# A two-layer decoder on one Trainium2 core: residual sums moved into matmul accumulation, groups unrolled, other order in the attention prologues

## The chip, the core and the metric

The kernel runs on one core of a Trainium2 chip, written in Bass by hand: each engine has its own program, and the programs meet at semaphores. TensorE multiplies (its results go to PSUM, 8 banks of 128 x 512 float32), VectorE, ScalarE and GpSimd work on the results, and SyncE issues most of the DMAs. The metric is the device time of one execution in microseconds, as the median of several; less is better. The names L12 and so on are lines of the kernel before.

## What is computed

Six residual steps on x (16 sequences of 128 tokens, 128 features), each followed by a layer norm. Cut to what matters:

```python
x = ln(x + attn0(x))    # rmsnorm, mamba, + xn, rmsnorm, then a mixture of 8 experts (top 2)
x = ln(x + xattn0(x, ctx))   # "x": 16 heads, keys = 128 own tokens and 77 of the context
x = ln(x + ffn0(x))     # "f": attention over 128 tokens, gated by a router, then @ Wp.T + bp
x = ln(x + attn1(x))    # second mamba: y @ W_out
x = ln(x + xattn1(x, ctx))   # "r": rotary attention over the 77 context tokens, masked
x = ln(x + ffn1(x))     # 8 experts, top 2, with a capacity

def ln(x):              # over the 128 features
    m = mean(x); return (x - m) / sqrt(var(x) + 1e-5)
# inside attn0:  xm = rmsnorm(mamba(xn) + xn)
# inside ffn0:   out = h * gate;  return out @ Wp.T + bp      (h: heads joined)
```

A layer norm needs the centred sum of x and the branch. Centring is linear: the centred sum is the centred x plus the centred branch, and a branch whose last weight matrix has centred columns comes out centred.

## The kernel before

**Layout.** Features lie on the 128 partitions, tokens along the free dimension. Four sequences make a group (`TOK` = 512 columns, one PSUM bank), and there are `GROUPS` = 4. All steps but the last run group by group in a loop over the groups (`Fori`, one on each of TensorE, ScalarE, VectorE and GpSimd; L687, L1011, L1344, L308), whose waits count with the loop's register. The experts of the last step follow behind, the first group straight and three in a loop of their own (L768).

**Order inside a group**, written out by hand on every engine: first mamba (16 states in turn, L463), norm 1, experts of the first step, norm 2, attention x, norm 3, attention f, norms 6 and 4, second mamba, norm 5, attention r. Norm 6 is the last norm of the group before, done beside the gates of f. The preparation of the next group's first mamba is spread over the second mamba and attention r (`ahead_...`).

**Mamba.** For each state VectorE multiplies a row spread by TensorE (L436) into the drive (L1176) and scans (L1181); GpSimd multiplies the scan by C (L326); TensorE adds the products up in banks 4 and 5 (L424). At the end VectorE gates the sum (L1187), and TensorE projects it with `out_w` (L489) into bank 4. The residual is added by VectorE into `res` (L1349 with xn, L1462 with x3).

**A norm** (`norm`, L342 on TensorE, L1071 on VectorE): for norms 2 to 6 TensorE multiplies `res` by the centring matrix (L348, bank `CENTRE`), ScalarE squares it (L783), TensorE averages the squares over the features (L351), ScalarE takes logarithm and exponent (L793, L795), and VectorE multiplies (L1078). Norm 1 is not centred.

**An attention** (`attend`, L561, L964, L1228): for each sequence j and block of keys p, `scores` fills banks 0 to 3 (L577), VectorE takes the maximum over the keys (`top`, L1235) and splits the maxima (`split_tops`, L1248), TensorE turns them (`turn_tops`, L586, bank 0), ScalarE copies them (L970). Then TensorE forms the scores again, turned, less the maximum (`batch`, L599 and L603, banks 4 to 6), ScalarE takes exponents (L984), TensorE multiplies with the values (L622, bank 7), turns the product (L632), VectorE divides by the sum (L1256, L1259), and the heads are turned back (`back`, L639, bank 0). Attention x has two blocks of keys (128 and 77), f one of 128, r one of 77. `stay_awake` issues small products whose result nobody reads.

**Around them.** For x, q, k and v are formed in banks 0, 1 and 3 (L700 to L702) and ScalarE masks q four times (L1026). In f, TensorE projects the heads with `fp` (L725, bank 4), VectorE copies that, multiplies by the spread gates (L1439) and adds bias and x2 (L1440).

## Time and profile before

| | us |
|---|---|
| median of three timed runs | 1891.45 |
| lowest and highest of them | 1890.18 and 1898.0 |
| the profiled execution | 1895.15 |
| its span from first to last record | 1893.4 |
| TensorE busy in it | 1564.0 |
| VectorE, ScalarE, GpSimd busy | 961.8, 876.1, 375.1 |

The mean granted clock of TensorE was 0.962 of full speed. The page lists busy times, and the chain of work that ended last: followed back from the last instruction, at each step to what released it. "issue" is time in which an engine waited for nothing that the profile shows. A timeline row gives start, duration, engine and line, and in brackets how long the engine was idle before it and what ended that. In TensorE's rows a float32 product counts as two instructions (two passes), and a row of several passes ends with the last one's results: a pass of 512 columns follows the one before it after 0.43 us.

### The profile page before, as it was taken

How to read it: one execution, taken by the hardware profiler on the slowest of the kernel's cores; microseconds unless marked ns; L12 is line 12 of the kernel's file. 1: busy time of each engine (PE TensorE's matmuls, PEld its weight loads, DVE VectorE, ACT ScalarE, POOL GpSimd, SP SyncE). 2: the span in 40 equal slices, each digit the busy share in tenths (PEclk: the TensorE clock that was granted, in tenths of full speed). 3: DMA queues.
4: the chain of work that ended last, by engine and by line, in shares of the span. 5: the costliest groups of instructions: out<-in, count | busy, mean ns of one | idle time of the engine just before them, and what ended most of it. 6: DMA issues, size and time to landing. Idle time of an engine off the chain costs nothing.

```text
span 1893.4 us, 23988 instructions
## 1 busy us (share of the span) xinstructions
PE 1564.0 (83%) x8524; PEld 701.5 (37%) x8556; DVE 961.8 (51%) x1355; ACT 876.1 (46%) x1460; POOL 375.1 (20%) x166
## 2 busy tenths in 40 slices
PE   3789887797798786877987878878888788899998
PEld 1234443242344332332443423324444234444343
DVE  4943336857634349567343486594334784322222
ACT  4633435545444356454333464453343644344544
POOL 0800001805300007235000054180000270000000
PEclk8999989999999999999999989899998999899999
DMA  4000000000000000000000000000200000000000
GB/s 176 6 1 0 2 1 1 1 5 7 0 1 2 1 1 0 5 8 0 1 1 1 1 0 4 3 6 1 89 2 1 1 0 1 0 1 6 6 0 11
DMA packets 3122, 16.75 MB, mean 9 GB/s; under 512 B 465, under 2 KB 977, under 8 KB 2257
## 3 DMA queue, kind: packets, MB, share of 16 engines
q1 hardware_dynamic: 2704, 10.90, 1.6%
q0 software_dynamic: 288, 4.19, 0.5%
q8 instruction: 73, 1.20, 0.3%
q14 instruction: 57, 0.46, 0.1%
HBM read 14.05 MB, written 1.05 MB: 8 GB/s over the span
## 4 chain that ended last, share of the span: by engine, by line
PE 58%; DVE 18%; issue 9%; POOL 7%; ACT 7%; DMA 0%; another core or an unknown queue 0%; DVEq 0%; POOLq 0%; ACTq 0%; SPq 0%
PE ps L506 12%; PE ps L523 11%; POOL arena L326 6%; PE ps L599 5%; DVE arena L1181 4%; PE ps L577 4%; PE ps L622 4%; PE ps L424 3%; DVE mx L1235 3%; DVE ps L1176 2%; PE ps L603 2%; PE ps L339 1%; POOL driven L314 1%; PE ps L351 1%; PE ps L632 1%
## 5 line engine op out<-in xcount | busy, mean ns | idle before, releaser
L949 ACT ACTIVATE arena<-ps 128x512 f32<-128x512 f32 x256 | 152.2, 597 | 274.4 <-PE ps L523 274.3
L506 PE MATMUL ps<-arena,moe_out 128*128 128x512 f32 x512 | 265.4, 600 | 15.8 <-ACT arena L949 15.8
L424 PE MATMUL ps<-arena,pw 128*128 128x512 f32 x512 | 242.3, 596 | 13.0 <-POOL arena L326 12.9
L1181 DVE TENSOR_TENSOR_SCAN arena<-dA,ps 128x1024 f32<-128x1024 f32 x96 | 219.5, 2287 | 17.9 <-DVE ps L1176 16.2
L314 POOL TENSOR_TENSOR driven<-shared,b_sb 128x1024 f32<-128x1024 f32 x16 | 37.6, 2353 | 880.1 <-DVE shared L1159 880.1
L984 ACT ACTIVATE arena<-ps 128x512 f32<-128x512 f32 (+1 forms) x256 | 136.6, 593 | 147.8 <-PE ps L603 64.6
L1217 DVE TENSOR_TENSOR arena<-ps,arena 128x512 f32<-128x512 f32 x64 | 44.3, 692 | 306.7 <-ACT arena L941 266.6
L1235 DVE TENSOR_REDUCE mx<-ps 128x16 f32<-128x2048 f32 (+1 forms) x64 | 119.5, 1867 | 135.2 <-PE ps L577 135.2
L326 POOL TENSOR_TENSOR arena<-arena,sq 128x1024 f32<-128x1024 f32 x64 | 150.8, 2356 | 56.1 <-PE ps L424 31.3
L326 POOL TENSOR_TENSOR arena<-arena,rs 128x1024 f32<-128x1024 f32 x64 | 150.5, 2352 | 15.9 <-DVE arena L1181 15.0
L506 PEld LDWEIGHTS ps<-arena,moe_out 128*128 128x128 f32 x512 | 97.4, 192 | 142.7 <-issue 127.4
L424 PEld LDWEIGHTS ps<-arena,pw 128*128 128x128 f32 x512 | 95.6, 190 | 108.1 <-issue 76.3
L523 PE MATMUL ps<-x,moe_in 128*128 (+1 forms) x256 | 133.3, 605 | 0.0
L523 PE MATMUL ps<-even_result,moe_in 128*128 128x512 f32 x256 | 132.0, 600 | 0.0
L448 PE MATMUL ps<-bcs,sel 96*128 96x512 bf16 x160 | 64.6, 414 | 78.9 <-DVE ps L1176 27.9
L599 PE MATMUL ps<-shared 32*128 32x512 f32 (+1 forms) x512 | 126.4, 637 | 3.2 <-ACT arena L984 3.2
L339 PE MATMUL ps<-ident 128*128 128x512 bf16 x430 | 115.6, 403 | 0.0
L436 PE MATMUL ps<-bcs,sel 96*128 96x512 bf16 x192 | 60.3, 397 | 53.6 <-DVE arena L1181 33.0
L577 PE MATMUL ps<-shared 32*128 32x77 f32 (+1 forms) x2048 | 79.0, 294 | 20.1 <-DVE shared L1402 9.2
L915 ACT ACTIVATE dA<-rb,a_neg 128x508 f32<-128x508 f32 x96 | 63.9, 712 | 63.1 <-DVE arena L1181 57.2
L915 ACT ACTIVATE dA<-shared,a_neg 128x508 f32<-128x508 f32 x96 | 63.9, 712 | 60.6 <-DVE arena L1181 58.7
L622 PE MATMUL ps<-arena,vp 77*32 77x128 f32 (+1 forms) x2048 | 72.2, 284 | 19.6 <-ACT arena L984 19.6
(313 smaller groups left out, 2115.8 us busy)
## 6 DMA issues: line engine op xcount, KB each, us to landing
pw<-params SPq DMA_DIRECT2D x1, 2169.0 KB, 13.3
moe_in<-w_in POOLq DMA_DIRECT2D x1, 2048.0 KB, 7.9
moe_out<-w_out POOLq DMA_DIRECT2D x1, 2048.0 KB, 12.0
moe_in<-w_in SPq DMA_DIRECT2D x1, 2048.0 KB, 9.2
moe_out<-w_out SPq DMA_DIRECT2D x1, 2048.0 KB, 13.7
x_in<-x_t SPq DMA_DIRECT2D x5, 256.0 KB, 3.1
out<-even_result SPq DMA_DIRECT2D x4, 256.0 KB, 2.3
sel<-selectors SPq DMA_DIRECT2D x1, 768.0 KB, 8.7
```

The lines of the kernel that those rows point to most:

```text
L326: pool.tensor_tensor(hc[:, n % 2, :, :], hs[:, n % 2, :, :], c_sb[n % 2][:, :].unsqueeze(1).broadcast_to([128, HALF, TOK]), ALU.mult).then ...
L339: pe.matmul(ps[:, bank, :], ident16[:, :], ident16[:, :].unsqueeze(1).broadcast_to([128, 4, L]), start=True, stop=True)
L424: mm = pe.matmul(ps[:, 4 + h, :], ident, seed[:, h, :] if n < 0 else hc[:, n % 2, h, :], start=(n < 0), stop=(n == NS - 1))
L506: mm = pe.matmul(ps[:, 2 + e % 2, :], moe_out[:, e, f, :], gelu[:, i % 4, :], start=(f == 0), stop=(f == SLICES - 1))
L523: pe.matmul(ps[:, i % 2, :], moe_in[:, e, f * 128:(f + 1) * 128], src, start=True, stop=True).then_inc(S("up"), 1)
L577: mm = pe.matmul(ps[:, r, i * keys:(i + 1) * keys], qm[quad(r), i, j * L:(j + 1) * L], kt[quad(r), j, at:at + keys], start=(a != "r"), sto ...
L599: pe.matmul(ps[0:keys, 4 + (k + u) % 3, :], kt[quad(r), j, at:at + keys], qm[quad(r), :, j * L:(j + 1) * L], start=True, stop=False)
L622: mm = pe.matmul(ps[quad(r), 7, i * L:(i + 1) * L], vp[0:keys, n, j, 4 * r + i, :], pt[0:keys, 4 * b + r, i * L:(i + 1) * L], start=(b == ...
L949: act.activation(gelu[:, i % 4, :], ps[:, i % 2, :], ACT.Gelu).then_inc(S("gelu"), 1)
L984: act.activation(pt[0:keys, u, :], ps[0:keys, 4 + k % 3, :], ACT.Exp, scale=scale).then_inc(S("exp"), 1)
L1181: dve.tensor_tensor_scan(hs[:, n % 2, :, :].rearrange("p h t -> p (h t)"), decays.rearrange("p h t -> p (h t)"), drive.rearrange("p h t -> ...
L1235: dve.tensor_reduce(mx[:, p, :].rearrange("p (r i) -> p r i", r=4), ps[:, 0:4, 0:4 * keys].rearrange("p r (i t) -> p r i t", i=4), AX.X, A ...
```

## The change

- The loops over the groups on four engines become straight code. The loop of the last step's experts and that of SyncE stay.
- First mamba: ahead of the wait for the gated sum, TensorE multiplies xn by the identity into bank 6, and the projection is added there. The sum of VectorE goes; square and norm read bank 6.
- Second mamba: TensorE multiplies x3 by the centring matrix into bank 0 ahead of the same wait, and the projection with centred weights is added there. The sum on VectorE and the centring product of norm 5 go.
- f: two products (x2, and the bias spread over the columns, each by the centring matrix) go to bank 3 ahead of the last `back`. VectorE adds that bank to the gated projection, whose weights are centred. The centring product of norm 4 goes; its square and norm read `res`.
- `centre_weights` on VectorE centres `out_w1` and `fp` once, between experts of the first group.
- Attention x: q, k and v in banks 4, 5 and 6; 2 fillers, not 6; the first scores wait for k, and for each masked q apart; the second block's go to banks 4 to 7; no fillers behind either.
- f and r: 6 fillers behind the first scores, not 9. In all three `scores(1, 0)` stands ahead of `turn_tops(0)`, whose result goes to bank 7.

```diff
@@ -234,6 +234,8 @@
         block = ctx.enter_context(nc.Block())
         DRIVE, C_BANK = (0, 2), (6, 7)
+        OUT_BANK = (6, 0)
+        TOP_BANK = (7, 0, 0, 0)
         POOL_STATES = (1, 5, 9, 13)
@@ -262,10 +264,13 @@
                 return LAST
             return g * 6 + ORDER.index(i) if i < 7 else LAST + 1 + g
+
+        CENTRED = (2, 3, 6, 5)
+
         def centred_before(i, g):
             if g is END:
-                return GROUPS * 5
-            return g * 5 + ORDER.index(i) - 1 if i < 7 else GROUPS * 5 + 1 + g
+                return GROUPS * 4
+            return g * 4 + CENTRED.index(i) if i < 7 else GROUPS * 4 + 1 + g
@@ -344,9 +349,10 @@
                 nth = norms_before(i, g)
                 if gate:
                     gate()
+                if src is not None:
+                    pe.matmul(ps[:, CENTRE[i], :], W("center"), src, start=True, stop=True).then_inc(S("centred"), 1)
                 if i >= 2:
-                    pe.matmul(ps[:, CENTRE[i], :], W("center"), src, start=True, stop=True).then_inc(S("centred"), 1)
-                    stay_awake(4, 2)
+                    stay_awake(7 if i == 4 else 4, 2)
                 pe.wait_ge(S("squared"), nth + 1)
                 pe.matmul(ps[:, MEAN[i], :], W("mean"), sq[:, :], start=True, stop=True).then_inc(S("var"), 1)
                 if more:
@@ -484,11 +490,18 @@
+
+                bank = OUT_BANK[l]
+                if l == 0:
+                    pe.matmul(ps[:, bank, :], ident, xn[:, :], start=True, stop=False)
+                else:
+                    pe.wait_ge(S("weights_centred"), 2)
+                    pe.matmul(ps[:, bank, :], W("center"), x3[:, :], start=True, stop=False)
                 pe.wait_ge(S("gated"), turn + 1)
                 for h in range(HALF):
-                    mm = pe.matmul(ps[:, 4, :], W(f"out_w{l}")[:, h * D:(h + 1) * D], seed[:, h, :],
-                                   start=(h == 0), stop=(h == HALF - 1))
-                mm.then_inc(S("mamba_out"), 1)
+                    mm = pe.matmul(ps[:, bank, :], W(f"out_w{l}")[:, h * D:(h + 1) * D], seed[:, h, :],
+                                   start=False, stop=(h == HALF - 1))
+                mm.then_inc(S("res1" if l == 0 else "centred"), 1)
                 if l == 1:
                     values(ctx_in[:, :], "ctx_used", 5, W("rv"), CTX)
@@ -564,17 +577,23 @@
                 def scores(j, p):
+
                     n, at, keys = blocks[p]
-                    if j or p:
+                    first = 4 if j == 0 and p else 0
+                    if j == 1 and p == 0:
+                        pe.wait_ge(S("maxed"), blocks_before(a, g) + 1)
+                    elif j:
                         pe.wait_ge(S("maxed"), blocks_before(a, g) + j * len(blocks) + p)
-                    if j and p == 0:
+                    if j > 1 and p == 0:
                         pe.wait_ge(S("tops_copied"), nth(a, g) + j)
                     if a == "r":
                         for r in range(4):
                             pe.matmul(ps[:, r, 0:4 * CTX], ident16[:, :], mask_rows[:, :, :], start=True, stop=False)
                     for i in range(4):
+                        if a == "x" and j == 0 and p == 0:
+                            pe.wait_ge(S("q_masked_x"), g * 4 + i + 1)
                         for r in range(4):
-                            mm = pe.matmul(ps[:, r, i * keys:(i + 1) * keys], qm[quad(r), i, j * L:(j + 1) * L],
+                            mm = pe.matmul(ps[:, first + r, i * keys:(i + 1) * keys], qm[quad(r), i, j * L:(j + 1) * L],
                                            kt[quad(r), j, at:at + keys], start=(a != "r"),
                                            stop=(a != "r" or i == 3))
                     mm.then_inc(S("scores"), 1)
@@ -583,7 +602,7 @@
-                        mm = pe.matmul(ps[:, 0, i * L:(i + 1) * L], tops[:, i, :], ident16[:, :], start=True, stop=True)
+                        mm = pe.matmul(ps[:, TOP_BANK[j], i * L:(i + 1) * L], tops[:, i, :], ident16[:, :], start=True, stop=True)
                     mm.then_inc(S("tops_turned"), 1)
@@ -639,11 +658,14 @@
-                    scores(0, p)
-                    stay_awake(4, 9 if p == 0 else 6)
+                scores(0, 0)
+                if len(blocks) == 2:
+                    pe.wait_ge(S("qkv_x"), g + 1)
+                    scores(0, 1)
+                else:
+                    stay_awake(4, 6)
+                scores(1, 0)
                 turn_tops(0)
-                scores(1, 0)
@@ -668,6 +690,8 @@
                 if a == "f":
                     pe.matmul(ps[:, CENTRE[6], :], W("center"), res6[:, :], start=True,
                               stop=True).then_inc(S("centred"), 1)
+                    pe.matmul(ps[:, 3, :], W("center"), x2[:, :], start=True, stop=False)
+                    pe.matmul(ps[:, 3, :], W("center"), W("fbp").to_broadcast([128, TOK]), start=False, stop=True)
                 else:
@@ -684,7 +708,7 @@
-            with pe.Fori(0, GROUPS) as g:
+            for g in range(GROUPS):
@@ -697,12 +721,11 @@
-                pe.matmul(ps[:, 0, :], W("xq"), x1[:, :], start=True, stop=True).then_inc(S("q_mm_x"), 1)
-                pe.matmul(ps[:, 1, :], W("xk"), x1[:, :], start=True, stop=True).then_inc(S("k_mm_x"), 1)
-                values(x1[:, :], "v_mm_x", 3, W("xv"), L)
-                stay_awake(5, 6)
-                pe.wait_ge(S("qkv_x"), g + 1)
-                pe.wait_ge(S("q_masked_x"), g * 4 + 4)
+                pe.matmul(ps[:, 4, :], W("xq"), x1[:, :], start=True, stop=True).then_inc(S("q_mm_x"), 1)
+                pe.matmul(ps[:, 5, :], W("xk"), x1[:, :], start=True, stop=True).then_inc(S("k_mm_x"), 1)
+                values(x1[:, :], "v_mm_x", 6, W("xv"), L)
+                stay_awake(7, 2)
+                pe.wait_ge(S("kt_x"), g + 1)
@@ -722,6 +745,7 @@
                 pe.matmul(ps[:, MEAN[6], :], W("mean"), sq[:, :], start=True, stop=True).then_inc(S("var"), 1)
+                pe.wait_ge(S("weights_centred"), 2)
                 pe.matmul(ps[:, 4, :], W("fp"), hT[:, :], start=True, stop=True).then_inc(S("proj_f"), 1)
@@ -730,11 +754,11 @@
                 stay_awake(7, 6)
-                norm(4, g, res[:, :], lambda: pe.wait_ge(S("res4"), g + 1))
+                norm(4, g, None, None)
...
-                norm(5, g, res[:, :], lambda: pe.wait_ge(S("res5"), g + 1), lambda: ahead_dt(g + 2))
+                norm(5, g, None, None, lambda: ahead_dt(g + 2))
@@ -774,12 +798,15 @@
-                if i >= 2:
+                if i == 1:
+                    act.wait_ge(S("res1"), g + 1)
+                    src = ps[:, OUT_BANK[0], :]
+                elif i == 4:
+                    act.wait_ge(S("res4"), g + 1)
+                    src = res[:, :]
+                else:
                     act.wait_ge(S("centred"), centred_before(i, g) + 1)
                     src = ps[:, CENTRE[i], :]
-                else:
-                    act.wait_ge(S("res1"), g + 1)
-                    src = res[:, :]
                 act.activation(sq[:, :], src, ACT.Square).then_inc(S("squared"), 1)
@@ -1023,7 +1050,7 @@
-                    act.activation(qm[:, i, :], ps[:, 0, :], ACT.Identity, bias=bqm[:, i:i + 1],
+                    act.activation(qm[:, i, :], ps[:, 4, :], ACT.Identity, bias=bqm[:, i:i + 1],
                                    scale=W("head_mask")[:, i:i + 1]).then_inc(S("q_masked_x"), 1)
@@ -1072,7 +1099,7 @@
                     guard(i, g)
-                if i >= 2:
+                if src is None:
@@ -1231,9 +1258,12 @@
+                    if j == 1 and p == 0:
+                        dve.wait_ge(S("tops"), nth(a, g) + 1)
                     dve.wait_ge(S("scores"), blocks_before(a, g) + j * len(blocks) + p + 1)
                     dve.tensor_reduce(mx[:, p, :].rearrange("p (r i) -> p r i", r=4),
-                                      ps[:, 0:4, 0:4 * keys].rearrange("p r (i t) -> p r i t", i=4),
+                                      ps[:, first:first + 4, 0:4 * keys].rearrange("p r (i t) -> p r i t", i=4),
                                       AX.X, ALU.max).then_inc(S("maxed"), 1)
@@ -1292,6 +1322,17 @@
+
+            weights = Chain(dve, S("dve_weights"))
+
+            def centre_weights(name):
+
+                w = W(name).rearrange("p (h d) -> p h d", d=D)
+                mean = tmp[:, 0:w.shape[1]]
+                weights.link(dve.tensor_reduce(mean, w, AX.X, ALU.add))
+                weights.link(dve.tensor_scalar(mean, mean, -1.0 / D, None, ALU.mult))
+                dve.tensor_tensor(w, w, mean.unsqueeze(2).broadcast_to([128, w.shape[1], D]),
+                                  ALU.add).then_inc(S("weights_centred"), 1)
@@ -1341,15 +1382,13 @@
-            with dve.Fori(0, GROUPS) as g:
+            for g in range(GROUPS):
                 c = Chain(dve, S("dve_order"), g * DVE_LINKS)
                 mamba(0, g, c)
                 ahead_guard(g + 2)
-                dve.wait_ge(S("mamba_out"), g * 2 + 1)
-                dve.tensor_tensor(res[:, :], ps[:, 4, :], xn[:, :], ALU.add).then_inc(S("res1"), 1)
                 dve.wait_ge(S("res1"), g + 1)
                 ahead_norm(g + 2)
-                norm(1, g, res[:, :], xm[:, :], "n1")
+                norm(1, g, ps[:, OUT_BANK[0], :], xm[:, :], "n1")
@@ -1380,14 +1419,18 @@
+                    elif g == 0 and e == CONV:
+                        centre_weights("out_w1")
+                    elif g == 0 and e == CONV + 1:
+                        centre_weights("fp")
                 experts(0, g, c, qf[:, :], between=tap)
                 norm(2, g, None, x1[:, :], "n2")
                 dve.wait_ge(S("k_mm_x"), g * 2 + 2)
-                dve.tensor_scalar(kt[:, :, 0:L], seqs(ps[:, 1, :]), W("xbk"), None, ALU.add)
+                dve.tensor_scalar(kt[:, :, 0:L], seqs(ps[:, 5, :]), W("xbk"), None, ALU.add).then_inc(S("kt_x"), 1)
                 dve.wait_ge(S("v_mm_x"), g * 2 + 2)
-                value(3, L, 0, "xbv").then_inc(S("qkv_x"), 1)
+                value(6, L, 0, "xbv").then_inc(S("qkv_x"), 1)
@@ -1437,9 +1480,8 @@
-                dve.scalar_tensor_tensor(res[:, :], qt[:, :], W("fbp"), x2[:, :], ALU.add,
-                                         ALU.add).then_inc(S("res4"), 1)
-                norm(4, g, None, x3[:, :], "n4")
+                dve.tensor_tensor(res[:, :], qt[:, :], ps[:, 3, :], ALU.add).then_inc(S("res4"), 1)
+                norm(4, g, res[:, :], x3[:, :], "n4")
@@ -1458,8 +1500,6 @@
-                dve.wait_ge(S("mamba_out"), g * 2 + 2)
-                dve.tensor_tensor(res[:, :], ps[:, 4, :], x3[:, :], ALU.add).then_inc(S("res5"), 1)
                 dve.wait_ge(S("ctx_used"), g + 1)
```

The loops of ScalarE and GpSimd change in the same way as the two shown, and `copy_tops` reads `TOP_BANK[j]`.

What this makes of the order, at three places. TensorE, start of attention x in the kernel before, from the q product on (`pw` holds all weights, `odd_result` is x1, `shared` holds q, k and others):

```order
L700 MATMUL ps<-odd_result,pw 128x512 [waits n2]
L701 MATMUL ps<-odd_result,pw 128x512
L557 MATMUL ps<-pw,odd_result 128x128 x4
L339 MATMUL ps<-ident16 128x512 x6
L705 ISA [waits qkv_x]
L577 MATMUL ps<-shared 128x128 [waits q_masked_x]
L577 MATMUL ps<-shared 128x128 x15
L339 MATMUL ps<-ident16 128x512 x9
L569 ISA
L577 MATMUL ps<-shared 128x77 [waits maxed]
L577 MATMUL ps<-shared 128x77 x15
L339 MATMUL ps<-ident16 128x512 x6
```

And in the changed kernel, from the third quarter of the first scores on (L596 is L577 of before, L605 is L586, L618 is L599):

```order
L596 MATMUL ps<-shared 128x128 [waits q_masked_x]
L596 MATMUL ps<-shared 128x128 x3
L596 MATMUL ps<-shared 128x128 [waits q_masked_x]
L596 MATMUL ps<-shared 128x128 x3
L596 MATMUL ps<-shared 128x77 [waits qkv_x]
L596 MATMUL ps<-shared 128x77 x15
L596 MATMUL ps<-shared 128x128 [waits maxed]
L596 MATMUL ps<-shared 128x128 x15
L605 MATMUL ps<-ident16,tops 128x128 [waits tops]
L605 MATMUL ps<-ident16,tops 128x128 x3
L618 MATMUL ps<-shared 128x512 [waits tops_copied]
```

The scores are split by the masked copies, no filler stands between the blocks, and sequence 1's scores stand ahead of the turned maxima.

TensorE, end of a group in the kernel before: the projection of r, then the loop's end.

```order
L639 MATMUL ps<-pw,shared 128x128 [waits normed]
L746 MATMUL ps<-shared,pw 128x512 [waits head_r]
L687 REGISTER_ALU
L687 COMPARE_AND_BRANCH
L749 MATMUL ps<-res6,pw 128x512 [waits res6]
```

The same place in the changed kernel, between the first two groups (`bcs0` and `sel` spread the rows of the first mamba):

```order
L658 MATMUL ps<-pw,shared 128x128 [waits normed]
L770 MATMUL ps<-shared,pw 128x512 [waits head_r]
L442 MATMUL ps<-bcs0,sel 128x512 [waits bc_split0]
L442 MATMUL ps<-bcs0,sel 128x512
L454 MATMUL ps<-bcs0,sel 128x512
L454 MATMUL ps<-bcs0,sel 128x512 [waits dbu,dtu0]
```

The next group's first rows follow the projection with no branch between.

TensorE, end of attention f in the kernel before (`res6` is the residual for norm 6):

```order
L632 MATMUL ps<-pw,shared 128x128 x3
L669 MATMUL ps<-res6,pw 128x512
L639 MATMUL ps<-pw,shared 128x128 [waits normed]
L720 MATMUL ps<-pw,shared 128x17 [waits head_f]
L720 MATMUL ps<-pw,shared 128x17 x3
```

And in the changed kernel (`even_result` is x2):

```order
L651 MATMUL ps<-pw,shared 128x128 x3
L691 MATMUL ps<-res6,pw 128x512
L693 MATMUL ps<-even_result,pw 128x512
L694 MATMUL ps<-pw 128x512
L658 MATMUL ps<-pw,shared 128x128 [waits normed]
L743 MATMUL ps<-pw,shared 128x17 [waits head_f]
```

Two products of 512 columns now stand between the last turned product and the last turn back.

## Rows read from the trace of the kernel before

**Rows 1.** the page: engine table (busy us, share, instructions), and the chain by engine:

```profile
PE 1564.0 (83%) x8524; PEld 701.5 (37%) x8556; DVE 961.8 (51%) x1355; ACT 876.1 (46%) x1460; POOL 375.1 (20%) x166
...
PE 58%; DVE 18%; issue 9%; POOL 7%; ACT 7%; DMA 0%; another core or an unknown queue 0%; DVEq 0%; POOLq 0%; ACTq 0%; SPq 0%
```

**Rows 2.** waits: engine line <- releaser: us in total, times, longest; one DMA queue:

```profile
DVE arena L1217 <- ACT arena L941: 266.6, 53, 10.4
...
DVE arena L1181 <- DVE ps L1176: 16.2, 85, 0.2
...
PE ps L436 <- issue: 7.8, 3, 2.7
...
ACT dA L915 <- issue: 5.9, 3, 2.0
...
PE ps L603 <- issue: 5.1, 32, 0.2
...
q8 instruction: 73, 1.20, 0.3%
```

**Rows 3.** timeline at a loop's end (start us, us, engine line, operation, idle before):

```profile
826.11 0.75 DVE L1484 SCALAR_TENSOR_TENSOR res<-ps,pw,even_result 128x512 f32<-128x512 f32 x1 [1.29 <-PE ps L746]
...
829.64 1.23 DVE L1176 TENSOR_TENSOR ps<-ps,ab 128x1024 f32<-128x1024 f32 x1 [2.78 <-PE ps L436]
...
831.76 3.62 PE L424 MATMUL ps<-yacc,pw 128*128 128x512 f32 x4
```

**Rows 4.** timeline of TensorE, prologue of the cross-attention x:

```profile
587.24 1.17 PE L577 MATMUL ps<-shared 32*128 32x128 f32 x32 [0.78 <-ACT top_rows L970]
...
588.21 1.06 PE L599 MATMUL ps<-shared 32*128 32x512 f32 x6
...
590.82 1.13 PE L577 MATMUL ps<-shared 32*128 32x77 f32 x32 [0.80 <-DVE mx L1235]
```

**Rows 5.** timeline of ScalarE and VectorE, same stretch:

```profile
576.13 2.78 ACT L1026 ACTIVATE shared<-ps,bqm,pw 128x512 f32<-128x512 f32 x4 [1.94 <-PE ps L700]
...
580.31 2.29 DVE L1235 TENSOR_REDUCE mx<-ps 128x16 f32<-128x2048 f32 x1 [1.54 <-PE ps L577]
...
583.86 1.44 DVE L1235 TENSOR_REDUCE mx<-ps 128x16 f32<-128x1232 f32 x1 [1.25 <-PE ps L577]
```

**Rows 6.** timeline of TensorE, prologue of attention f:

```profile
650.48 0.40 PE L586 MATMUL ps<-ident,tops 128*128 128x128 bf16 x4 [0.87 <-DVE tops L1249]
...
652.62 1.06 PE L599 MATMUL ps<-shared 32*128 32x512 f32 x6
...
655.84 0.40 PE L586 MATMUL ps<-ident,tops 128*128 128x128 bf16 x4 [1.41 <-DVE tops L1249]
```

**Rows 7.** timeline of TensorE, prologue of attention r:

```profile
794.95 1.03 PE L599 MATMUL ps<-shared 32*77 32x512 f32 x6
```

**Rows 8.** timeline of TensorE and VectorE, end of the first mamba:

```profile
499.49 1.98 PE L489 MATMUL ps<-yacc,pw 128*128 128x512 f32 x4 [0.46 <-DVE yacc L1187]
...
501.51 0.69 DVE L1349 TENSOR_TENSOR res<-ps,xn 128x512 f32<-128x512 f32 x1 [1.48 <-PE ps L489]
```

**Rows 9.** timeline of TensorE, end of the second mamba:

```profile
774.59 1.98 PE L489 MATMUL ps<-shared,pw 128*128 128x512 f32 x4 [0.28 <-DVE shared L1187]
...
779.17 1.12 PE L351 MATMUL ps<-sq,pw 128*128 128x512 f32 x2 [0.26 <-ACT sq L783]
```

**Rows 10.** timeline of TensorE, end of attention f and head of its norm:

```profile
680.34 0.31 PE L639 MATMUL ps<-pw,shared 128*128 128x128 f32 x1
...
688.23 1.13 PE L348 MATMUL ps<-res,pw 128*128 128x512 f32 x2 [0.45 <-DVE res L1440]
```

**Rows 11.** TensorE in stretches: us, busy (instructions), granted clock, DMA share, GB/s:

```profile
582.00:586.00 4.00, 2.82 (x40) 1.00 0.00 0
...
654.00:658.00 4.00, 2.59 (x25) 1.00 0.00 0
...
658.00:662.00 4.00, 4.00 (x66) 0.57 0.00 0
```

8 lines of the change are left out of this document (4 added, 4 removed).

## The prediction

> **What bounds the kernel now.** I read the engine table and the chain first [rows 1]. TensorE is busy 83% of the span, but only 58% of the chain that ended last is TensorE. The rest is hand-overs, so the kernel is bound by its dependent steps in the attention prologues, the norms and the loop ends, where TensorE waits. Next came the waits by cause [rows 2]: TensorE sat 7.8 us before L436 three times, with nothing that released it, and ScalarE 5.9 us before L915 three times. These are the three jumps back of the loop over the groups. Then I read the timelines of one group (the second, 441 to 826 us; the others repeat it) at each place that the diff touches [rows 3 to 10], and at last the granted clock there [rows 11]. The sum is made against the profiled execution, 1895.15 us with a span of 1893.4 us; the median of the three timed runs is 1891.45 us, 3.7 us less.
>
> **Loops unrolled.** Between two groups TensorE ends L746 at 826.0 and starts the next L436 at 828.7. VectorE has L1484 done at 826.86 and needs L436 for its first product, which it starts at 829.64 after 2.78 us idle [rows 3]. Without the jump L436 follows L746 directly and ends before 826.6, so that L1484 is late next: the product starts at about 826.9, 2.7 us earlier. ScalarE's own jump (2.0 us) ends sooner and is hidden either way. Three boundaries give 8.1. The same gap lets TensorE's clock fall: L424 right after it takes 3.62 us for four passes [rows 3], where the same shape takes 1.98 at full clock [rows 8], 1.64 us more. In one of the boundaries this passes on about 0.8 to VectorE; in the others the scans cover it. I take **-8.9**. The mambas themselves hold VectorE's gap of 0.19 us between product and scan, 85 times, 16.2 us [rows 2]. The loop's waits on registers become waits on constants, but the three waits stand, so I take 0 of it and keep -16 as the other end, and it is a rival.
>
> **Cross-attention prologue (x).** Before, the scores of sequence 0 wait until all four masked copies of q are there (ScalarE, 576.13 to 578.91), and the first maximum starts at 580.31 [rows 5]. The second block's scores wait for that maximum, because both use banks 0 to 3 (their own maximum is at 583.86); sequence 1's scores (587.24) come behind the turned maxima and their copy; the first exponent products (L599) start at 588.21, and the second block of sequence 1 at 590.82 [rows 4]. Now the copies are waited for one by one. The first three quarters of the scores run at 578.0 to 578.85 and the last after 578.95, so the maximum starts at 579.4: 0.9 earlier. The second block goes to banks 4 to 7 beside the first maximum, so both maxima (2.29 and 1.44) run back to back until 583.15: 1.2 more. Sequence 1's scores run under the second maximum. Three small steps of VectorE (0.7) make them ready for the turn at 583.85, then come the turn (0.41), the copy (0.61) and L599, at 585.0: 3.2 earlier. Sequence 1's maximum starts at 583.9 and ends at 586.15, so the next block no longer waits for it, only for the products before it: 3.9 earlier in all, once the exponents (3.2 earlier) have made room in the banks. From there the rounds pass VectorE, TensorE and ScalarE in turn with no outside event, so the shift stays to the end of the stage. **-3.9 x 4 = -15.6**.
>
> **f and r prologues.** Sequence 1's scores now stand ahead of the turned maxima. In f the turn waits for them (end 651.15; maxima ready at 650.43, turn before at 650.48), so L599 gains only 0.5 (652.62 to 652.1). But sequence 1's maximum starts at 651.15 and no longer at 652.88, and the next turn, which waited 1.41 us until 655.84, comes at 654.1 [rows 6]. **-1.7 x 4 = -6.8**. In r the maximum takes 1.44, and the next turn does not wait for it; only the copy's wait is hidden, L599 at 794.95 [rows 7] moves to 794.55. **-0.4 x 4 = -1.6**.
>
> **Residual of the first mamba.** xn is added by a product with the identity ahead of the projection. VectorE's sum (0.69, 501.51) leaves the path [rows 8]. The two new passes (0.43 each) start at 498.87 behind L360, and only 0.62 us were free before L489 at 499.49, so L489 starts 0.24 later and, being in a stream, ends 0.14 later. The square reads PSUM. Net **-0.6 x 4 = -2.6** (unrounded 0.65).
>
> **Residual of the second mamba.** The sum on VectorE and the centring product leave the path; a centring product of x3 comes ahead. It starts at 774.15, where 0.43 us were free, so L489 ends at 776.9 and not at 776.57. The square can run at 776.9 to 777.5; TensorE has L557's eight small passes (0.9 in all) and two fillers until 778.03. So the mean product, L351 at 779.17, moves to 778.03 [rows 9]. **-1.14 x 4 = -4.6**.
>
> **Residual of f.** At the head L348 (1.14 us, 688.23) leaves the path, and res4 costs 0.69 and not 0.75: -1.2 [rows 10]. But the two products that replace it (four passes of 0.43) stand ahead of the last back-turn L639 at 680.34, whose input is ready at 680.26, and L639 is on the chain: L1270, the logits and all the gates wait behind it. That is +1.7 [rows 10]. Net **+0.5 x 4 = +2.0**: this part of the edit loses by itself.
>
> **Centring the weights**: six VectorE instructions once, in experts 4 and 5 of the first group. VectorE idles 5.0 us (266.6 / 53) before each expert's first sum [rows 2], which hides them; without that cover, at half of the 0.69 that 512 columns take, they would cost about 2 us once. 0.
>
> **The clock.** In x the fillers (9, 6 and 4 of 6) go. The stretch 580.4 to 585.0 then holds about 1.6 us of products. At 654 to 658 TensorE was busy 2.59 of 4 us and the granted clock fell right behind, to 0.57 of full speed; x kept 1.00 with 2.82 busy [rows 11]. One fall costs up to 1.64 us: 0 to +6.6 for four x prologues; between these ends I take half, 3.3, since the row of f and the row of x point opposite ways. In f and r fewer fillers stand before the next step, and where the clock is low they were late themselves; I take 1.8 back. Sum **+1.5**. The Trainium skill (TensorE: Matmul & The Clock Gate, section on a second HAM failure mode) says that short idle gaps between groups of products can be enough to make the clock swing, which speaks against this part of the change. Taken as a rule for every x prologue it would put the sum at 1858 us against the median; with no fall at all it is 1851.
>
> **Sum**: -8.9 -15.6 -6.8 -1.6 -2.6 -4.6 +2.0 +1.5 = -36.6. From 1895.15 this gives 1858.6, and against the median of 1891.45 it is **1855 us**, 1.9% less.
>
> **Rivals.**
> (a) *Falling clock*: x and also f run at half clock through their first round in every group, +6.6 and +6.6 in place of +1.5: 1867. For it: the fall in rows 11. Against: x ends its prologue 4 us sooner, and f loses its longest gap.
> (b) *The shift does not last*: a later hand-over in x and f takes over, and only what the first L599 gains remains: 3.2 and 0.5 at first, of which half is lost by the end. -8 in place of -22.4: 1869. Against: each turn in f and x now waits for VectorE's maxima [rows 6], which come earlier by the full amount.
> (c) *Cheaper waits in straight code*: half of the 0.19 gaps go, -8 more, as VectorE sets the mamba's pace and GpSimd is just behind: 1847; all of them, 1839.
> (d) *Code supply, slower*: the straight code is some four times as long, and all of it must be brought in. If TensorE stalled 2.6 us (one jump's price, 7.8 / 3) about once every 120 us, 17 stalls would cost 44 us: 1899. It turns into a loss beyond 14 stalls. Against: besides the three jumps the only gap of TensorE with no releaser is 0.2 us, and the largest queue marked instruction moved 1.20 MB already [rows 2], 70 bytes for each of the 17,080 products and weight loads that TensorE executed [rows 1], which fits loop bodies that were brought in anew each time. The Trainium skill (Runtime: NRT & Kernel Launch, section Instruction fetch mechanics) says that fetching ahead is purely sequential and that a taken branch breaks it; by that rule the straight code stalls less, and the rows so far agree.
> (e) *The gap is not the jump*: the 2.7 us stay. 1863.
>
> **How the numbers follow.** Forecast as summed 0.55 (own range 1847 to 1863), (a) 0.10, (b) 0.11, (c) 0.12, (e) 0.05, (d) 0.03, and 0.04 for anything else, half of it near no change. The range goes from 1844, inside (c), to 1868, which takes in (a) and half of (b). A measurement here tells 0.5% (9.5 us) from no change. Faster by more: 0.94; same 0.03; slower 0.03.
>
> **What would show it.** Right: no gap of TensorE without a releaser between groups, and the product behind it within 0.1 us of VectorE's last sum; in x the two first maxima back to back, L599's counterpart some 10 us after the q product starts and not 13.2; the second turn in f 7.8 us after the first scores start, not 9.5; 1.1 us less from the projection of the second mamba to the mean; 1.7 us more between the last normed head of f and its logits. Wrong: groups that are less than 5 us shorter than before, a granted clock of 0.5 in x, or gaps with no releaser inside a group.

## The result and the profile after

The changed kernel takes 1871.9 us (median of four runs), the kernel before 1893.7 beside it: a ratio of 0.987, 95% interval 0.983 to 0.991. It is 1.3% faster, and a gain was forecast, but the time lies 17 us above the predicted 1855 and 4 us above the range. Its four runs are 1859.6, 1870.0, 1873.8 and 1874.4 us at mean granted clocks of 0.962, 0.954, 0.952 and 0.951: the time follows TensorE's clock. The profiled execution is the last of these (span 1871.5 us), so the trace of before is to be held against it: 21.9 us less in the span.

The page, engine table and chain:

```profile
PE 1564.9 (84%) x8440; PEld 699.8 (37%) x8472; DVE 956.7 (51%) x1353; ACT 876.1 (47%) x1460; POOL 374.7 (20%) x166
...
PE 61%; DVE 18%; ACT 8%; POOL 7%; issue 5%; DMA 0%; another core or an unknown queue 0%; DVEq 0%; POOLq 0%; ACTq 0%; SPq 0%
```

Against [rows 1] the share of "issue" in the chain fell from 9% to 5%. The jumps of TensorE were only 7.8 us of it, 0.4% of the span. The rest goes with the straight code of the other engines: the share is also 5% in only_straight and in pe_loop below, which keeps TensorE's jumps. It buys little, since the chain then runs through other waits. But TensorE executed 84 products fewer (the fillers of x among them) in the same busy time, 1564.9 against 1564.0 us. The same work has become slower, and the averages hide where. So I cut both spans at the same marks of VectorE: the first product and the gating of each mamba, and the product that ends each norm. Sums over the four groups, in us (the last 3.6 us of the span lie behind the last mark):

| stretch | before | after | difference | forecast |
|---|---|---|---|---|
| first mamba | 233.4 | 239.1 | +5.7 | -0.8 |
| its gating to its norm (residual) | 31.7 | 29.2 | -2.5 | -2.6 |
| experts | 270.9 | 272.3 | +1.4 | 0 |
| x and its norm | 254.6 | 251.4 | -3.2 | -15.6, and 3.3 of clock |
| f to its normed head | 197.9 | 191.1 | -6.7 | -6.8 + 6.8, clock about -1 |
| gates of f, norm | 25.9 | 21.1 | -4.8 | -4.8 |
| second mamba | 232.9 | 235.1 | +2.2 | 0 |
| its gating to its norm (residual) | 33.6 | 28.6 | -5.0 | -4.6 |
| r and the group's end | 202.2 | 189.7 | -12.5 | -9.7, clock about -1 |
| last stage, code unchanged | 270.7 | 275.1 | +4.4 | 0 |
| start, and preparing the second mamba | 136.0 | 135.2 | -0.8 | 0 |

The residuals and the gates came in within 0.1 us a group of the forecast. x gave a fifth of what it should, f and r gave more, and four stretches got longer in which the change makes nothing slower by its own work.

**The loop's end**, timeline of TensorE and VectorE:

```profile
814.97 1.12 PE L770 MATMUL ps<-shared,pw 128*128 128x512 f32 x2 [0.38 <-DVE shared L1300]
...
815.93 0.60 PE L442 MATMUL ps<-bcs,sel 96*128 96x512 bf16 x2
...
816.20 0.75 DVE L1524 SCALAR_TENSOR_TENSOR res<-ps,pw,even_result 128x512 f32<-128x512 f32 x1 [1.29 <-PE ps L770]
...
816.87 1.22 DVE L1203 TENSOR_TENSOR ps<-ps,ab 128x1024 f32<-128x1024 f32 x1
```

L442 follows L770 with nothing between them, and VectorE's first product follows its last sum with no idle time. In [rows 3] 2.78 us lay there.

**The prologue of x** (second group), timelines of VectorE and of TensorE, and then the stretches (length, busy and instructions of TensorE, weight loads, VectorE, ScalarE, GpSimd, then the granted clock):

```profile
571.45 3.64 DVE L1265 TENSOR_REDUCE mx<-ps 128x16 f32<-128x2048 f32 x2 [0.78 <-PE ps L596]
```

```profile
566.88 1.12 PE L724 MATMUL ps<-odd_result,pw 128*128 128x512 f32 x2 [1.30 <-DVE odd_result L1105]
...
573.80 1.17 PE L596 MATMUL ps<-shared 32*128 32x128 f32 x32 [1.56 <-DVE mx L1265]
575.85 0.61 PE L605 MATMUL ps<-ident,tops 128*128 128x128 bf16 x4 [0.88 <-DVE tops L1279]
577.15 2.08 PE L618 MATMUL ps<-shared 32*128 32x512 f32 x6 [0.69 <-ACT top_rows L997]
...
580.55 2.01 PE L596 MATMUL ps<-shared 32*128 32x77 f32 x32
```

```profile
570.00:574.00 4.00, 2.44 (x69) 2.17 (x72) 3.22 (x6) 0.83 (x2) 0.00 (x0) 1.00 0.00 0
574.00:578.00 4.00, 2.43 (x39) 1.63 (x38) 3.86 (x5) 0.60 (x1) 0.00 (x0) 0.68 0.02 4
578.00:582.00 4.00, 3.67 (x36) 1.73 (x32) 0.12 (x1) 1.57 (x3) 0.00 (x0) 0.50 0.00 0
582.00:586.00 4.00, 4.00 (x29) 1.64 (x29) 2.05 (x4) 1.08 (x3) 0.00 (x0) 0.54 0.00 0
```

The order works as forecast: two maxima back to back (3.64 us), and L618, the counterpart of L599, 10.27 us after the product for q started, where before it was 13.2 us [rows 4]. But at 575 us TensorE falls to half clock, stays there for some ten microseconds while it is busy nearly all the time, and takes 2.08 us for six products that had taken 1.06. The same stands in all four groups.

**The end of f**, timeline of TensorE:

```profile
668.20 0.66 PE L651 MATMUL ps<-pw,shared 128*128 128x128 f32 x4 [0.24 <-ACT shared L1002]
668.69 1.02 PE L691 MATMUL ps<-res,pw 128*128 128x512 f32 x2
669.55 1.02 PE L693 MATMUL ps<-even_result,pw 128*128 128x512 f32 x2
670.41 1.02 PE L694 MATMUL ps<-pw 128*128 128x512 f32 x2
671.27 0.27 PE L658 MATMUL ps<-pw,shared 128*128 128x128 f32 x1
```

L693 and L694, the new centring products, stand ahead of the last back-turn L658: 3.07 us from turn to back-turn; in the trace of before it was 1.36 (L639 of [rows 10] starts at 680.34, the turn at 678.98). That is the 1.7 us.

**The start of the first mamba** (third group), timelines of TensorE and of GpSimd:

```profile
824.50 0.54 PE L454 MATMUL ps<-bcs,sel 96*128 96x512 bf16 x1 [1.02 <-ACT sq L930]
824.82 3.47 PE L430 MATMUL ps<-arena,pw 128*128 128x512 f32 x4
```

```profile
828.47 2.36 POOL L331 TENSOR_TENSOR arena<-arena,sq 128x1024 f32<-128x1024 f32 x1 [3.24 <-PE ps L430]
```

This fall of the clock is new at this place. A running sum L430 takes 3.47 us instead of 1.88, GpSimd waits 3.24 us for it, and the whole mamba moves back.

### The profile page after: what moved, and what is told of

The parts are those of the page before. It is cut to its first block, busy times and chain, and to the rows that moved or that the text cites. A ratio compares the mean times of both kernels' runs of the same rounds, so it can differ in the third digit from the quotient of the medians.

```text
span 1871.5 us, 21397 instructions
## 1 busy us (share of the span) xinstructions
PE 1564.9 (84%) x8440; PEld 699.8 (37%) x8472; DVE 956.7 (51%) x1353; ACT 876.1 (47%) x1460; POOL 374.7 (20%) x166
## 3 DMA queue, kind: packets, MB, share of 16 engines
q8 instruction: 64, 1.05, 0.2%
HBM read 14.05 MB, written 1.05 MB: 8 GB/s over the span
## 4 chain that ended last, share of the span: by engine, by line
PE 61%; DVE 18%; ACT 8%; POOL 7%; issue 5%; DMA 0%; another core or an unknown queue 0%; DVEq 0%; POOLq 0%; ACTq 0%; SPq 0%
PE ps L536 12%; PE ps L519 12%; PE ps L618 6%; DVE arena L1208 6%; POOL arena L331 6%; PE ps L430 4%; PE ps L641 4%; PE ps L596 4%; PE ps L622 3%; DVE mx L1265 2%; DVE ps L1203 2%; ACT arena L1011 1%; POOL driven L319 1%; PE ps L357 1%; PE ps L651 1%
## 5 line engine op out<-in xcount | busy, mean ns | idle before, releaser
L430 PE MATMUL ps<-arena,pw 128*128 128x512 f32 x512 | 250.8, 614 | 17.4 <-POOL arena L331 17.4
L618 PE MATMUL ps<-shared 32*128 32x512 f32 (+1 forms) x512 | 137.7, 708 | 11.5 <-ACT top_rows L997 8.2
L430 PEld LDWEIGHTS ps<-arena,pw 128*128 128x128 f32 x512 | 95.9, 194 | 122.9 <-issue 78.1
L442 PE MATMUL ps<-bcs,sel 96*128 96x512 bf16 x192 | 60.9, 400 | 47.9 <-DVE arena L1208 36.8
L596 PE MATMUL ps<-shared 32*128 32x77 f32 (+1 forms) x2048 | 76.5, 289 | 19.5 <-DVE mx L1265 10.3
L1208 DVE TENSOR_TENSOR_SCAN arena<-ps,driven 128x1024 f32<-128x1024 f32 x32 | 73.1, 2285 | 26.2 <-POOL arena L331 26.2
```

The lines of the kernel that those rows point to most:

```text
L430: mm = pe.matmul(ps[:, 4 + h, :], ident, seed[:, h, :] if n < 0 else hc[:, n % 2, h, :], start=(n < 0), stop=(n == NS - 1))
L596: mm = pe.matmul(ps[:, first + r, i * keys:(i + 1) * keys], qm[quad(r), i, j * L:(j + 1) * L], kt[quad(r), j, at:at + keys], start=(a != "r"),
L618: pe.matmul(ps[0:keys, 4 + (k + u) % 3, :], kt[quad(r), j, at:at + keys], qm[quad(r), :, j * L:(j + 1) * L], start=True, stop=False)
L1208: dve.tensor_tensor_scan(hs[:, n % 2, :, :].rearrange("p h t -> p (h t)"), decays.rearrange("p h t -> p (h t)"), drive.rearrange("p h t -> ...
```

## The experiments

Theory: the missing microseconds are low clock on TensorE, because the change took away fillers and left waits; in x the fillers' absence costs more than the order gives. Rivals: the shift in x is lost at a later hand-over whatever the clock (my rival b); straight code itself slows the ring inside the mambas. In all tables below a stretch is the sum over four groups as above, in us.

**x_fill.** The changed kernel with ten fillers in x:

```
 scores(0, 0)
+stay_awake(7, 4)
 pe.wait_ge(S("qkv_x"), g + 1)
 scores(0, 1)
 ...
 scores(1, 0)
+pe.wait_ge(S("maxed"), blocks_before(a, g) + 2)
+stay_awake(4, 3)
 turn_tops(0)
+stay_awake(4, 3)
```

> The changed kernel with filler products put back into the prologue of x alone: four between the scores of the two blocks, three ahead of the first turn and three behind it. Theory (the clock took x's gain): TensorE stays at 2.4 GHz through the first round, the first six exponent products take 1.1 us and not 2.08, and each x stage is 2 to 3 us shorter than the 62.9 us of the changed kernel: 8 to 12 us in all, near 1861 us. Rival (a later hand-over takes the shift, whatever the clock): the granted clock rises, but the x stages stay within 0.7 us of 62.9, and the time within 3 us of 1871.9.

Measured: 1853.4 us (1852.8 to 1854.0), ratio to before 0.979 (0.977 to 0.980), 18.5 us under the changed kernel, where 8 to 12 were expected. x takes 59.46 us in each group, 237.8 in sum. TensorE in the second group, timeline and stretches:

```profile
570.16 0.40 PE L605 MATMUL ps<-ident,tops 128*128 128x128 bf16 x4
570.39 0.81 PE L344 MATMUL ps<-ident 128*128 128x512 bf16 x3
571.24 1.13 PE L618 MATMUL ps<-shared 32*128 32x512 f32 x6
```

```profile
568.00:572.00 4.00, 3.68 (x48) 1.94 (x48) 3.86 (x6) 0.60 (x1) 0.00 (x0) 1.00 0.02 4
572.00:576.00 4.00, 3.67 (x46) 1.74 (x44) 2.10 (x4) 1.73 (x4) 0.00 (x0) 1.00 0.00 0
```

The clock stays at 1.00, L618 takes 1.13 us, and it starts 10.06 us after the product for q (561.18). The shift does last to the end of the stage: rival (b) is out. Between the two traces lie 19.7 us. 13.6 of them are in x, and 6.7 are falls that no longer come in r and in two of the first mambas; the start is 1.2 us longer.

**no_fill.** The kernel before, old order, without its fillers between the scores of x (`if len(blocks) == 1:` ahead of `stay_awake(4, 9 if p == 0 else 6)`).

> The kernel before with the nine and six filler products between the scores of x left out, and nothing else: the old order of the prologue without its fillers. Theory (the fillers hold the clock, not the order): TensorE's clock falls in all four x prologues as in the changed kernel, the first exponent products take about 2 us, and each x stage grows by 1.5 to 3.5 us from 63.65: 6 to 14 us more than before, 1900 to 1908. Rival (the new order itself makes the clock fall, by its 64 score products in a row and the wait behind them): the x stages stay within 0.5 us of 63.65 and the time within 3 us of before.

Measured: 1897.7 us (ratio 1.002, 1.001 to 1.004). x grows to 262.7 from 254.6, 2.0 us a group: it is the fillers, not the order. TensorE at half clock there:

```profile
578.71 2.00 PE L577 MATMUL ps<-shared 32*128 32x77 f32 x32 [2.41 <-DVE mx L1236]
583.00 0.61 PE L586 MATMUL ps<-ident,tops 128*128 128x128 bf16 x4 [2.28 <-DVE tops L1250]
```

The whole kernel loses only 4 us, less than expected. Its trace is of the fastest of its ten runs (1893.6 us), and in it f is 11.2 us shorter (186.6 against 197.9): f's own falls do not come there. Its second mambas take 235.4 us, 2.5 more than in the kernel before. So the four cases for x are: old order 63.65 us with fillers and 65.7 without, new order 59.46 with and 62.9 without. The order is worth 4.2 us where the clock holds and 2.8 where it falls, and the lack of fillers costs 3.4 and 2.0.

**x_four.** Only the first of the three groups of fillers, `stay_awake(7, 4)` between the blocks' scores.

> The changed kernel with only the four fillers between the scores of the two blocks of x, not the three ahead of the first turn nor the three behind it. If it is the long wait of TensorE behind the score products (1.6 us of idle at 572 to 574) that makes the clock fall, these four are enough and x is 59.5 us; if the two shorter waits around the turn do it as well, the clock falls a step later and x stays above 61.5.

Measured: a single run, 1859.5 us, which is also the time of the changed kernel's fastest run, so that the total tells nothing. x is 59.46 us in three groups and 63.39 in the first. The four fillers can be enough; they are not safe everywhere.

**only_straight.** The kernel before with `for g in range(GROUPS):` in place of the four `Fori` loops.

> The kernel before with its loop over the groups written out on all four engines, nothing else. My sum: three boundaries of 2.7 us go and 0.8 of clock, 8.9 us less, 1884 us. Theory for the longer mambas (they come with the straight code: VectorE's cheaper waits change the rhythm of the ring over VectorE, ScalarE, TensorE and GpSimd): the two mambas of the four groups take 4 to 8 us more than before in sum, and the time is 1886 to 1890. Rival (the mambas' extra time is a clock that falls because of the other edits): the mambas stay within 1.5 us of before in sum, and the time is 1884 or less.

Measured: 1885.7 us (ratio 0.996, 0.994 to 0.997), 8.3 less than before, forecast 8.9. The mambas grow by 3.3 and 2.2 us, the last stage by 4.5, and f (8.0) and r with the boundary (11.8) shrink. So the longer last stage and second mambas, and 3.3 of the 5.7 us of the first ones, already come with the straight code. They do not come with it alone: no_fill keeps all loops, and its second mambas are just as long (235.4). That the total meets the forecast is in part luck: r with the boundary gained 3.7 us more than the three jumps take and f gained 8.0, mostly by falls of the clock that did not come, while mambas and last stage lost 10.

VectorE's waits did get cheaper: in the changed kernel its product L1203 ends at 466.87 and the scan starts at 466.90, 0.03 us where it was 0.19 [rows 2]. It gives next to nothing, since the driven scans wait for GpSimd instead. Rows of the waits, the kernel before and the changed one:

```profile
DVE arena L1181 <- POOL arena L326: 6.9, 20, 0.4
```

```profile
DVE arena L1208 <- POOL arena L331: 26.2, 24, 2.3
```

**pe_loop.** The changed kernel with `with pe.Fori(0, GROUPS) as g:` on TensorE alone.

> The changed kernel with the loop over the groups kept on TensorE alone; the other engines stay straight. Theory (the gap is TensorE's jump): 2.6 to 2.8 us come back at each of three boundaries, 8 us more than the changed kernel, 1880. Rival (the gap was another engine's): under 1 us per boundary, within 3 us of the changed kernel. For the mambas: if it is TensorE's own waits on constants that change their rhythm, they fall back to the length of before; if it is VectorE's, they stay as in the changed kernel.

Measured: 1873.4 us (1862.3 to 1874.1), the same as the changed kernel. But the trace is of the fastest of its five runs (1862.3), and the changed kernel's of its slowest (1874.4). Of the 11.0 us between the two spans 8.5 lie in x and f, which this edit leaves alone. TensorE at the boundary:

```profile
810.70 1.12 PE L770 MATMUL ps<-shared,pw 128*128 128x512 f32 x2 [0.38 <-DVE shared L1300]
814.79 1.03 PE L442 MATMUL ps<-bcs,sel 96*128 96x512 bf16 x2 [2.96 <-issue]
...
818.04 3.07 PE L430 MATMUL ps<-yacc,pw 128*128 128x512 f32 x4
```

The jump is back, 2.96 us, and it is TensorE's: r with the boundary grows by 7.1 us, near the 8 expected. But in this pair of traces the mambas shrink by 7.4 (5.9 and 1.5). At the gap the clock falls at 814, and it is back by 821, with the end of the seeding sum. In the straight kernel it falls at 824, in the running sums. Past the first 20 us of a mamba the two traces keep the same step: the second mamba of the first group takes 58.30 against 58.77 us, and the difference stands already in VectorE's fifth product, 19.23 against 19.71 us after its first. So it is a fall's place, not a slower ring. The loop is not the only thing that moves it: 1.3 of the 5.9 us are in the first group, ahead of which there is no jump, and f_late has the shorter second mambas (233.7) with straight code. That earlier falls win back the 7 us in the usual run too fits the two medians, but is not shown. My expectation had 8 us more in the total and was wrong.

**f_late.** The changed kernel with f's two products moved to where only fillers stood:

```
-pe.matmul(ps[:, 3, :], W("center"), x2[:, :], start=True, stop=False)
-pe.matmul(ps[:, 3, :], W("center"), W("fbp").to_broadcast([128, TOK]), start=False, stop=True)
 ...
 pe.matmul(ps[:, 4, :], W("fp"), hT[:, :], start=True, stop=True).then_inc(S("proj_f"), 1)
-stay_awake(7, 3)
+pe.matmul(ps[:, 3, :], W("center"), x2[:, :], start=True, stop=False)
+pe.matmul(ps[:, 3, :], W("center"), W("fbp").to_broadcast([128, TOK]), start=False, stop=True)
```

> The changed kernel with the two centring products of f's residual moved from ahead of the last back-turn to behind the projection of f, in the place of three fillers. Theory (they stand on the chain, 1.7 us a group): the last back-turn comes 1.7 us earlier after the turn ahead of it, each f stage is 1.5 to 1.7 us shorter, and at most 0.25 us comes back at the gates: 5 to 7 us in all, near 1866. Rival (their place is covered by another wait, so that the delay is nominal): within 2 us of the changed kernel.

Measured: 1859.9 us (1856.8 to 1862.0), ratio to before 0.982 (0.980 to 0.984), 12 us under the changed kernel's median.

```profile
665.71 0.66 PE L651 MATMUL ps<-pw,shared 128*128 128x128 f32 x4 [0.24 <-ACT shared L1001]
666.20 1.02 PE L691 MATMUL ps<-res,pw 128*128 128x512 f32 x2
667.06 0.31 PE L658 MATMUL ps<-pw,shared 128*128 128x128 f32 x1
```

Turn to back-turn is 1.35 us again, 1.72 less. f shrinks by 8.8 us and the gates grow by 0.15. Of the 8.8, four times 1.72 are the products and the rest are falls of the clock in f (44.8 us in the group without one, 46.1 with it). The total gained twice what was expected; what lies above f's part is clock elsewhere (mambas 3.0, last stage 2.8, x 1.3 the other way).

**x_f.** Both edits together.

> The changed kernel with both single edits: the fillers in x and f's two centring products behind the projection of f. If the two gains are independent: 18.5 us from the fillers and 12 us from f's products against 1871.9, 1841. If a part of f_late's 12 us was a luckier clock elsewhere, only 1.7 us a group adds to the 1853.4 us of x_fill: 1846.5. I expect 1843 to 1848.

Measured: 1841.5 us (1837.4 to 1845.8), ratio 0.971 (0.968 to 0.974): 30.4 us under the changed kernel, the sum of the two (18.5 and 12.0), and a little below the expected 1843 to 1848.

**m_fill.** x_fill with `stay_awake(5, 5 if l == 0 else 22)` behind the first row product of each mamba.

> x_fill with fillers at the start of the mambas too: 5 in the first mamba and 22 in the second, between the first row product and the wait for VectorE's second product. Theory (the mambas' extra time is a fall of the clock in their first steps): the first seeding sum of the second mamba takes 2 us and not 3.6, the second mamba comes down from 58.8 to 57.5 to 58 us, the first keeps 57.9 in all groups: 235.7 and 235.1 in sum become 232 and 231, near 1846. Rival (straight code slows the ring inside the mamba): both stay within 0.3 us of x_fill per group, 1853.

Measured: 1857.4 us (1851.8 to 1860.1), 4 us over x_fill, whose four runs lie inside this range; the trace is of the slowest run. The first mambas take 237.3 (235.7), the second ones 239.2 (235.1). My expectation had the opposite sign. TensorE in the second mamba of the second group, and the stretches:

```profile
691.34 4.91 PE L344 MATMUL ps<-ident 128*128 128x512 bf16 x22
...
704.08 3.24 PE L430 MATMUL ps<-arena,pw 128*128 128x512 f32 x4
```

```profile
696.00:700.00 4.00, 2.82 (x10) 1.09 (x9) 3.93 (x4) 2.36 (x6) 2.61 (x2) 1.00 0.00 0
700.00:704.00 4.00, 1.62 (x7) 0.53 (x5) 3.97 (x3) 3.25 (x6) 4.00 (x2) 0.92 0.00 0
704.00:708.00 4.00, 4.00 (x9) 1.72 (x8) 3.97 (x3) 2.29 (x4) 0.92 (x2) 0.65 0.00 0
```

The 22 fillers hold the clock over the wait at the start (without them, in x_fill, it falls there and the seeding sum takes 3.62 us). The seeding sum is fast, and then, in a stretch with 1.62 us busy in 4, the clock falls all the same and hits a running sum for which GpSimd waits. Putting the fall off cost 1.0 us a mamba more than leaving it, and that in all four groups (59.7 to 59.9 against 58.8).

**all_fill.** x_f with the fillers of m_fill and more wherever TensorE was idle over 0.6 us ahead of a step on the chain: 8 more ahead of the scores of f and r, 3 more between f's scores, 2 behind the first turn of f and r, 2 in each of the last two sequences of f and r, 1 or 2 ahead of the last back-turn, 2 ahead of norm 1's mean, 4 more behind each norm's mean, 3, 3 and 9 at the head of the last stage.

> x_f with fillers wherever the trace shows TensorE idle for over 0.6 us ahead of a step on the chain: mamba starts, norms, all attention prologues, the last two sequences of f and r, and the head of the last stage, where 32 small products took 7.0 us at half clock. Theory (each half-clock stretch costs 1 to 2 us, the head of the last stage 5): 22 stretches shrink to under 8, the granted clock rises above 0.985, and the time is 1820 to 1832. Rival (low clock costs only where it did so far, in x; elsewhere other engines cover it, and more fillers push the chain back by their own 0.24 us): 1843 or more.

Measured: 1838.6 us (1836.6 to 1840.1), above the expected 1820 to 1832 and only 3 us under x_f. Read in steps of 2 us, the half-clock stretches shrink from 31 in the changed kernel to 15, the mean granted clock is 0.981; f is 44.8 us in every group, the last stage 270.2. But the second mambas take 239.6, as in m_fill.

**best** and **best_b.** all_fill without the 22 fillers of the second mamba; best_b also without the 5 of the first.

> all_fill without the 22 fillers at the start of the second mamba, the rest as it was. Theory (there the fillers only put the fall of the clock off until the first running sums, where it delays GpSimd and the whole ring): the second mamba comes back from 59.9 to 58.3 to 58.8 us, 4.5 to 6 us in all, near 1833 against 1838.6. Rival (the long second mamba of all_fill has another cause): it stays at 59.5 or more, 1838.

> best without the 5 fillers at the start of the first mamba either. If those five act as the 22 did, the first mamba gets shorter than the 58.5 us that all_fill has on average, by up to 1 us a group; if they help where the boundary is short, it goes back to the 59 us that x_f and x_fill have, 1 to 3 us longer in all. I expect the second: 1835.

Measured: 1827.7 us (1826.0 to 1830.3), ratio to before 0.964 (0.963 to 0.965); best_b 1830.8 (1828.2 to 1833.2), ratio 0.965 (0.964 to 0.967). The second mambas are back at 234.6. best is 44 us faster than the changed kernel and 68 faster than the kernel before beside it (1895.8). In best_b the first mambas take 236.2 us for 233.9, as expected, but the runs of the two overlap, so that the 3 us between them are near the spread. The gate products of the last stage (L778 of the changed kernel), then best's page and the same products there (L789):

```profile
1593.57 7.00 PE L778 MATMUL ps<-pw,x 128*128 128x8 f32 x32 [2.17 <-DVE x L1105]
```

```profile
PE 1585.5 (87%) x8747; PEld 707.0 (39%) x8747; DVE 956.8 (52%) x1353; ACT 874.6 (48%) x1460; POOL 374.7 (21%) x166
...
PE 60%; DVE 18%; ACT 9%; POOL 8%; issue 5%; DMA 0%; DVEq 0%; POOLq 0%; ACTq 0%; SPq 0%
```

```profile
1554.57 3.74 PE L789 MATMUL ps<-pw,x 128*128 128x8 f32 x32 [0.22 <-DVE x L1116]
```

TensorE does 307 products more in best than in the changed kernel, and the kernel is shorter. The same 32 small products take 3.74 us at full clock and 7.00 at half; in the trace of before they took 6.05.

## Why the prediction was right and where it was wrong

- **Loops unrolled (-8.9).** Right in mechanism, and in the size of the gap: no gap without a releaser is left between groups, VectorE's 2.78 us of idle are gone, and the jump is TensorE's (2.96 us come back with its loop). That unrolling alone gave 8.3 us in all is partly luck, as said there. The step "the low clock behind the gap, 0.8 us, goes too" was wrong. The fall behind the gap did not vanish; it moved eight microseconds on, from VectorE's first product of the mamba to a sum that GpSimd waits for. L430 takes 3.47 us there, GpSimd's wait is 3.24 us where the same wait in x_fill without a fall is 1.55, and a first mamba takes 59.6 to 60.1 us against 57.9. In the second mambas the clock is low at the start in both kernels. In three groups of the kernel before it is back some 5 us behind VectorE's first product (58.06 us), in the fourth 7 us behind it (58.69), and in the changed kernel 7 us behind it in all four (58.77). Together that is +7.9 us in place of -0.8.
- **Waits on constants (0, rival c -8 to -16).** 0 was right. The gap went from 0.19 to 0.03 us, and a first mamba without a fall takes 57.90 us (x_fill), where the shortest of the kernel before takes 58.07 with one at its start: the driven scans wait for GpSimd.
- **x (-15.6).** The mechanism and its size were right at full clock: x_fill measures -16.8. The term that failed is the clock in x, for which the prediction set 3.3 us, half of 0 to 6.6, with one fall priced "up to 1.64 us". A fall in this place costs 3.4 us (62.9 against 59.46), because it lasts ten microseconds and a chain of products is on it: 2.08, 2.01 and 2.01 us in place of 1.1 each, nearly in a row on TensorE. And it comes in every group. The price follows the length of the fall: with the same code in x, a stage takes 61.1 us where the clock is low for some 3 us (second group of pe_loop), 61.4 at 7 (third group), 62.9 at 10 and 64.2 at 14 (second group of f_late). So 1.64 us was the price of a short fall. The row that was laid aside was f's: busy 2.59 of 4 us and then 0.57 [rows 11]. The stretches here hold 2.44 and 2.43. That is 13.6 us, 10.3 more than allowed, of which the order gave 1.2 back. Rival (a) had the right cause at half the size: 6.6 for x.
- **f (-6.8) and the back-turn (+1.7 a group).** Both right. The second turn comes 8.71 us after the first scores (637.54 to 646.25) and not 7.8, since a fall at 644 costs 0.9. The size shows where no fall is in f: 46.65 us in the old order (no_fill), 44.79 in the new with the products out of the way (f_late, fourth group), 1.86 a group. The back-turn is 1.72 us late, and moving the products gives that back. In sum f came out 6.7 us better than that because of the clock: by the same 46.65 the falls cost the kernel before 11.2 us in f, and in the changed kernel 47.78 - 44.79 - 1.72 = 1.27 a group, 5.1. The forecast had counted on about 1 of these 6; that the measured sum, -6.7, is so near the term for the order is chance.
- **r (-0.4 a group).** The first exponent products come 12.03 us after the product for q (771.31 to 783.34), where it was 12.49 before. r and the boundary together gained 12.5 us for 9.7 forecast; the rest is again clock (a group's r takes 46.3 us with a fall in it, 44.65 without).
- **Residuals of the mambas (-2.6, -4.6).** Measured -2.5 and -5.0. In the second, from the projection to the mean it is 3.02 us (765.11 to 768.13) and was 4.58 [rows 9]: the mean started right behind the fillers, and the small products were hidden as foreseen.
- **Residual of f at the head (-1.2 a group).** Measured -1.2 (-4.8 in sum). **Weights**: 1.0 and 0.8 us of VectorE once, both inside waits of over 4 us: 0, right.
- **What had no term.** The last stage, whose code is unchanged, took 4.4 us more. Its 32 gate products fell wholly into a half-clock stretch (7.00 us, 6.05 before), and a further fall follows. The same comes with only_straight (275.2). The experts took 1.4 more, with a fall in each group where before one group had it (68.1 us with, 67.6 without).
- **Code supply (d) and (e).** Nothing of them: no stalls inside a group, and the jump was the gap.
- **Two slips that change nothing.** With no fall at all the sum gives 1851.6, so 1852 and not 1851 us; and one stall in 120 us makes 16 of them and not 17.

Added up against the profiled execution: forecast -36.6, measured -21.9. The clock in x is 9.1 us of the miss, the mambas 8.7, the last stage and the experts 5.8, less 7.7 that f and r gained above the forecast, and 1.1 elsewhere. All but the last are one thing, as far as the traces show: where TensorE's clock is low. x_fill shows it by experiment for x, best for the second mambas; for the rest it is read from the traces. I had priced it at the places that the change touches, while the falls moved in the whole program.

What stays open: why a fall comes in one group and not in the next with the same instructions (x_four in x, the changed kernel's run of 1859.6 us against 1874.4). The traces show that it does, not what decides it.

## What to carry to other kernels

A filler on a waiting TensorE is a part of the schedule: if an edit shortens a stage by taking fillers out, put them back at the new waits, and price a fall by all products on the chain while the clock is low. Where TensorE must idle anyway, let the clock fall where another engine is the slower one, not ahead of a step that all wait for; more fillers can push it to a worse place. Extra work for TensorE goes behind the step that others wait for, in the place of fillers, not ahead of it.

## What the runs showed of the hardware that I had not expected

- TensorE stayed at half clock for about ten microseconds in x although it was busy in 3.67 and then 4.00 of 4 us; being busy again did not bring the clock back at once.
- Three gaps of 2.96 us cost nothing that can be measured: with TensorE's jumps put back the kernel took 1873.4 us (1862.3 to 1874.1) against 1871.9 (1859.6 to 1874.4). In the one trace of it the mambas were 7.4 us shorter.
- With ten fillers a group four runs lay within 1.2 us (x_fill), where the changed kernel spread over 14.7. The same ten fillers in x_f left a spread of 8.4, so it is not shown that they make the time steadier.
- Straight code did not cost TensorE anything in supply: the instruction queue q8 moved 1.05 MB against 1.20 [rows 2], and 1.20 again with TensorE's loop put back. The Trainium skill (Runtime: NRT & Kernel Launch, section Instruction fetch mechanics) says that a taken branch breaks the fetching ahead, and the 2.96 us with nothing to release them agree.
